# Down matrix and down bias of each expert tile through VectorE instead of TensorE

### What is the reference?

```python
# first mixture ("m2x" in the kernel)
h1 = jnp.einsum('bsd,edf->ebsf', x, W1) + b1[:, None, None, :]
h2 = jnp.einsum('bsd,edf->ebsf', x, W2) + b2[:, None, None, :]
h = h2 * jax.nn.silu(h1)
eo = jnp.einsum('ebsf,efd->ebsd', h, W3) + b3[:, None, None, :]
return jnp.einsum('bse,ebsd->bsd', comb, eo)
...
# second mixture ("m1x" in the kernel)
h = jax.nn.gelu(jnp.einsum('td,edh->eth', xf, W1), approximate=True)
y = jnp.einsum('eth,ehd->etd', h, W2)
out = jnp.einsum('etd,te->td', y, one_hot)
```

### What does the change do?

VectorE copies the down matrix of each tile from `down` to a ring of three (`wd`), picking it by a register that VectorE loads, and TensorE reads the ring at fixed addresses. The down bias is loaded once as a float32 row for each expert on all partitions; VectorE copies the tile's row to another ring (`bd`) and adds it where it moved the result out of PSUM before. TensorE's register loads and its product with the ones are gone, as are the three bf16 rows and the work that made them. In the second mixture only the matrix copy applies.

```diff
--- before.py
+++ after.py
@@ -1281,7 +1281,6 @@
         self.tri = st.sb("tri", [P, P])
         self.count = st.sb("count", [P, P])
         self.code = st.sb("code", [P, 2 * TILES + 3])
-        self.bf = st.sb("bf", [EXPERTS, D]) if biases is not None else None
         self.bias_rows = st.sb("bias_rows", [EXPERTS * self.KF, 2, P]) if biases is not None else None
         self.wload = st.sem("wload")
         self.params = st.sem("params")
@@ -1301,7 +1300,6 @@
         sp.dma_start(self.count[:, :], row(self.A["const_count"]).to_broadcast([P, P])).then_inc(self.params, 16)
         sp.dma_start(self.code[:, :], self.A["const_code"]).then_inc(self.params, 16)
         if self.biases is not None:
-            sp.dma_start(self.bf[:, :], self.biases[2]).then_inc(self.bias_in, 16)
             for n in range(2):
                 sp.dma_start(self.bias_rows[:, n, :], self.biases[n].rearrange("e (k f) -> (e k) f", f=P)).then_inc(self.bias_in, 16)
 
@@ -1311,7 +1309,7 @@
 
     name, top, biases, gated, NT, KF = ex.name, ex.top, ex.biases, ex.gated, ex.NT, ex.KF
     down = ex.down
-    rw, rb, tri, count, bf, params, bias_in = ex.rw, ex.rb, ex.tri, ex.count, ex.bf, ex.params, ex.bias_in
+    rw, rb, tri, count, params, bias_in = ex.rw, ex.rb, ex.tri, ex.count, ex.params, ex.bias_in
     with Stage(nc, name) as st:
 
         source = st.sb("source", [P, NT], U32)
@@ -1321,8 +1319,7 @@
         if biases is not None:
 
             bias_cols = st.sb("bias_cols", [P, 2, EXPERTS * KF])
-            bias_row = st.sb("bias_row", [3, EXPERTS, D], BF16)
-            ones_bf = st.sb("ones_bf", [3, P], BF16)
+            bias_row = st.sb("bias_row", [P, EXPERTS, D])
 
         with Stage(nc, name + "_r") as s:
             ones = s.sb("ones", [P, P])
@@ -1366,9 +1363,6 @@
             kept = s.sem("kept")
             dve_done = s.sem("dve_done")
             if biases is not None:
-                br = s.sb("br", [EXPERTS, D])
-                bp = s.sb("bp", [EXPERTS, 3, D], BF16)
-                bias_split = s.sem("bias_split")
                 bias_put = s.sem("bias_put")
                 psB = s.ps("psB", [P, 2, EXPERTS * KF])
                 bias_turned = s.sem("bias_turned")
@@ -1377,10 +1371,8 @@
                 def _(sp):
                     sp.dma_start(ex.tokens.rearrange("(p g) d -> p g d", p=P), tok[:, :, :]).then_inc(kept, 16)
                     if biases is not None:
-                        sp.wait_ge(bias_split, 1)
-                        for r in range(3):
-                            sp.dma_start(bias_row[r:r + 1, :, :], bp[:, r, :]).then_inc(bias_put, 16)
-                        sp.wait_ge(bias_put, 48)
+                        sp.dma_start(bias_row[:, :, :], ex.biases[2].rearrange("(a e) d -> a e d", a=1).to_broadcast([P, EXPERTS, D])).then_inc(bias_put, 16)
+                        sp.wait_ge(bias_put, 16)
                     sp.wait_ge(kept, 16)
 
                 @block.scalar
@@ -1400,7 +1392,7 @@
                         mm = pe.matmul(ps[:, EXPERTS * g:EXPERTS * (g + 1)], tokT[:, P * g:P * g + P], rw[:, :], start=True, stop=True)
                     mm.then_inc(logits, 1)
                     if biases is not None:
-                        pe.wait_ge(bias_in, 48)
+                        pe.wait_ge(bias_in, 32)
                         for n in range(2):
                             mm = pe.transpose(psB[:, n, :], ex.bias_rows[:, n, :], ident[0:EXPERTS * KF, 0:EXPERTS * KF])
                         mm.then_inc(bias_turned, 1)
@@ -1420,14 +1412,6 @@
                 def _(dve):
                     ch = Chain(dve, dve_done)
                     ch.tick(dve.memset(ones[:, :], 1.0))
-                    if biases is not None:
-                        ch.tick(dve.memset(ones_bf[:, :], 1.0))
-                        dve.wait_ge(bias_in, 48)
-                        hi, mid, lo = (bp[:, r, :] for r in range(3))
-                        ch.link(dve.tensor_copy(hi, bf[:, :]))
-                        ch.link(dve.tensor_tensor(br[:, :], bf[:, :], hi, ALU.subtract))
-                        ch.link(dve.tensor_copy(mid, br[:, :]))
-                        dve.tensor_tensor(lo, br[:, :], mid, ALU.subtract).then_inc(bias_split, 1)
                     dve.wait_ge(params, ex.PARAMS)
                     dve.wait_ge(logits, 1)
                     ch.link(dve.tensor_tensor(lg[:, :, :], ps[:, 0:TILES * EXPERTS].rearrange("p (g e) -> p g e", g=TILES), over(rb[:, :], TILES), ALU.add))
@@ -1526,14 +1510,17 @@
                     ch.link(dve.tensor_copy(source[:, :], repeat[:, :]))
 
         with Stage(nc, name + "_e") as s:
-            XR, WR, YR = 6, 4, 4
+            XR, WR, YR, DR = 6, 4, 4, 3
             KINDS = 2 if gated else 1
             xt = s.sb("xt", [P, XR, D])
             xtT = s.sb("xtT", [P, 3, P])
             w = s.sb("w", [P, WR, KINDS, FF])
             bias = s.sb("bias", [P, 3, 2, KF]) if biases is not None else None
+            bd = s.sb("bd", [P, DR, D]) if biases is not None else None
+            bd_ready = s.sem("bd_ready")
             act_out = s.sb("act_out", [P, 2, KF, P])
             hT = s.sb("hT", [P, 2, KF, P]) if gated else act_out
+            wd = s.sb("wd", [P, DR, KF, D])
             yo = s.sb("yo", [P, YR, D])
             psX = s.ps("psX", [P, 2, 512])
             psU = s.ps("psU", [P, 2, KF, P])
@@ -1549,6 +1536,7 @@
             act_ready = s.sem("act_ready")
             ACTS = KF if gated else 1
             h_ready = s.sem("h_ready") if gated else act_ready
+            down_ready = s.sem("down_ready")
             y_mm = s.sem("y_mm")
             y_ready = s.sem("y_ready")
             stored = [s.sem(f"stored{n}") for n in range(YR)]
@@ -1634,14 +1622,12 @@
                             mm.then_inc(gate_mm, 1)
 
                     def last_product(t):
-                        e = pe.value_load(eid[0:1, t:t + 1], min_val=0, max_val=EXPERTS - 1)
+                        pe.wait_ge(down_ready, t + 1)
                         pe.wait_ge(h_ready, ACTS * (t + 1))
                         if t >= 2:
                             pe.wait_ge(y_ready, t - 1)
                         for n in range(KF):
-                            mm = pe.matmul(psY[:, t % 2, 0:D], hT[:, t % 2, n, :], down[:, bass.ds(e, 1), n, :], start=(n == 0), stop=(n == KF - 1 and biases is None))
-                        if biases is not None:
-                            mm = pe.matmul(psY[:, t % 2, 0:D], ones_bf[:, :], bias_row[:, bass.ds(e, 1), :], start=False, stop=True)
+                            mm = pe.matmul(psY[:, t % 2, 0:D], hT[:, t % 2, n, :], wd[:, t % DR, n, :], start=(n == 0), stop=(n == KF - 1))
                         mm.then_inc(y_mm, 1)
 
                     for t in range(3):
@@ -1690,12 +1676,20 @@
                 @block.vector
                 def _(dve):
 
-                    def pick_bias(t):
+                    def pick(t):
                         e = dve.value_load(eid[0:1, t:t + 1], min_val=0, max_val=EXPERTS - 1)
-                        if t >= 3:
-                            dve.wait_ge(act_ready, KF * (t - 2))
-                            dve.wait_ge(h_ready, KF * (t - 2))
-                        dve.tensor_copy(bias[:, t % 3, :, :], bias_cols[:, :, bass.ds(KF * e, KF)]).then_inc(bias_ready, 1)
+                        if biases is not None:
+                            if t >= 3:
+                                dve.wait_ge(act_ready, KF * (t - 2))
+                                dve.wait_ge(h_ready, KF * (t - 2))
+                            dve.tensor_copy(bias[:, t % 3, :, :], bias_cols[:, :, bass.ds(KF * e, KF)]).then_inc(bias_ready, 1)
+                        if t >= DR:
+                            dve.wait_ge(y_mm, t - DR + 1)
+                        dve.tensor_copy(wd[:, t % DR, :, :].rearrange("p k d -> p (k d)"), down[:, bass.ds(e, 1), :, :].rearrange("p e k d -> p (e k d)")).then_inc(down_ready, 1)
+                        if biases is not None:
+                            if t >= DR:
+                                dve.wait_ge(y_ready, t - DR + 1)
+                            dve.tensor_copy(bd[:, t % DR, :], bias_row[:, bass.ds(e, 1), :].rearrange("p e d -> p (e d)")).then_inc(bd_ready, 1)
 
                     def hidden(t):
                         dve.wait_ge(gate_mm, t + 1)
@@ -1711,13 +1705,16 @@
                         dve.wait_ge(y_mm, t + 1)
                         if t >= YR:
                             dve.wait_ge(stored[t % YR], 16 * (t // YR))
-                        dve.tensor_copy(yo[:, t % YR, :], psY[:, t % 2, 0:D]).then_inc(y_ready, 1)
-
-                    if biases is not None:
-                        pick_bias(0)
+                        if biases is not None:
+                            dve.wait_ge(bd_ready, t + 1)
+                            dve.tensor_tensor(yo[:, t % YR, :], psY[:, t % 2, 0:D], bd[:, t % DR, :], ALU.add).then_inc(y_ready, 1)
+                        else:
```

(7 more changed lines are left out.)

### What does the profiler show before the change?

The page is one execution under the profiler, slowest core; times in us unless marked ns, Lnnn a source line. Parts: engine busy times, 40 slices in busy tenths (PEclk is TensorE's granted clock), DMA queues, the critical chain, the costliest instruction groups (busy, mean ns, idle before and its releaser), DMA issues. The chain is left out here.

```text
span 1313.3 us, 16936 instructions
## 1 busy us (share of the span) xinstructions
PE 965.6 (74%) x5225; PEld 476.2 (36%) x5225; DVE 937.7 (71%) x2008; ACT 765.6 (58%) x995; POOL 570.0 (43%) x490
## 2 busy tenths in 40 slices
PE   5886954799996369993756788888778886455375
PEld 2544342455553359992300011121111111144365
DVE  5676678688882634445789899999999999665301
ACT  4303666266666123441624999999999999721121
POOL 0004100022221046652357888878888788000363
PEclk9887977599998579997755555566665555755688
DMA  7000001131100046672242000010000100021245
GB/s 185 14 0 1 0 1 44 63 104 45 36 26 9 33 159 202 203 212 74 69 150 76 24 24 24 26 46 25 24 24 24 38 10 0 1 66 37 79 125 139
DMA packets 60936, 80.22 MB, mean 61 GB/s; under 512 B 15089, under 2 KB 38060, under 8 KB 60592
## 3 DMA queue, kind: packets, MB, share of 16 engines
q1 hardware_dynamic: 51856, 67.34, 17.4%
q0 software_dynamic: 3968, 8.13, 2.0%
q10 hardware_dynamic: 5024, 3.67, 0.9%
HBM read 63.57 MB, written 15.34 MB: 60 GB/s over the span
## 5 line engine op out<-in xcount | busy, mean ns | idle before, releaser
L2816 POOL TENSOR_TENSOR hb_t<-hb_t,hb_r 128x512 f32<-128x512 f32 x248 | 362.2, 1500 | 69.3 <-ACT hb_r L2626 67.8
L2829 DVE TENSOR_SCALAR hb_dpos<-hb_psR 128x1024 f32<-128x1024 f32 x128 | 155.7, 1217 | 23.1 <-PE hb_psR L2551 18.6
L2575 PE MATMUL hb_psO<-hb_t,ha_va 128*9 128x512 f32 x512 | 111.8, 972 | 60.9 <-ACT hb_t L2655 55.4
L2560 PE MATMUL hb_psR<-ha_q,ha_k 20*128 20x512 bf16 x256 | 126.1, 591 | 40.1 <-DVE hb_dpos L2829 40.1
L2837 DVE SCALAR_TENSOR_TENSOR hb_t<-hb_psR,hb_dpos 128x1024 f32<-128x1024 f32 x128 | 155.1, 1212 | 0.0
L2152 ACT ACTIVATE ga_att<-ga_psB 128x512 f32<-128x512 f32 (+3 forms) x256 | 100.8, 454 | 67.4 <-PE ga_psB L2078 47.5
L2551 PE MATMUL hb_psR<-ha_q,ha_k 78*128 78x512 bf16 x256 | 126.6, 597 | 8.4 <-DMA ha_k<-hsx 3.0
L2173 DVE TENSOR_REDUCE ga_nm<-ga_psA 128x1 f32<-128x128 f32 (+3 forms) x256 | 113.0, 485 | 21.6 <-PE ga_psA L2056 20.3
L2655 ACT ACTIVATE hb_t<-hb_t 128x4096 f32<-128x4096 f32 (+2 forms) x32 | 111.2, 3522 | 0.0
L2846 DVE SCALAR_TENSOR_TENSOR hb_r<-hb_t 128x1024 f32<-128x1024 f32 x64 | 103.2, 1612 | 0.0
L2023 POOL TENSOR_SCALAR_AFFINE_SELECT ga_att<-ga_att 128x512 f32<-128x512 f32 x48 | 30.5, 634 | 133.7 <-ACT ga_att L2152 133.7
(11 more groups left out here) (481 smaller groups left out, 2095.0 us busy)
## 6 DMA issues: line engine op xcount, KB each, us to landing
m2x_e_w<-in_L_ffn_W_dram SPq DMA_DIRECT2D x78, 256.0 KB
m1x_e_w<-in_L_ffn_W_dram SPq DMA_DIRECT2D x23, 256.0 KB
ga_q<-qx SPq DMA_DIRECT2D x48, 96.0 KB
ha_q<-hqx SPq DMA_DIRECT2D x48, 96.0 KB
ha_k<-hkx SPq DMA_DIRECT2D x48, 96.0 KB
hy_fwd<-in_const_fwd_dram SPq DMA_DIRECT2D x1, 2048.0 KB
f_down<-in_L_ffn_W_dram ACTq DMA_DIRECT2D x4, 512.0 KB, 4.4
hsx<-hp_aparts SPq DMA_DIRECT2D x6, 288.0 KB
```

What stands on the lines that cost most here:

```text
L2560: mm = pe.matmul(psR[:, side_slot(n), i, :], k[SIDE:SIDE + SROWS, it % 2, i0 + i, P * c:P * c + P], q[SIDE:SIDE + SROWS, it % 2, i0 + i, : ...
L2575: mm = pe.matmul(psO[32 * i:32 * i + VW, :], va[:, CH * (it // G) + c, HPG * (it % G) + i, :], t[:, (2 * it + form) % T_QUADS, 2 * half + ...
L2816: half_sum = pool.tensor_tensor(tt, tt, rr, ALU.add)
L2829: dve.tensor_scalar(dpos[:, n % 2, :], psR[:, dist_slot(n), :, :].rearrange("p i t -> p (i t)"), 0.0, None, ALU.max).then_inc(dpos_ready, 1)
```

### How long did it take before?

| | |
|---|---|
| time, median of 3 runs | 1295.57 us (1295.02 to 1296.13) |
| span of the profiled execution | 1313.3 us |
| TensorE busy | 965.6 us, 74% |
| VectorE busy | 937.7 us, 71% |
| ScalarE busy | 765.6 us, 58% |
| GpSimd busy | 570.0 us, 43% |
| down products, first mixture | start from 481.8 to 601.2 us, x39 tiles |
| down products, second mixture | start from 1240.6 to 1299.5 us, x23 tiles |

### What did the forecast say?

TensorE was taken to set the pace in the gated stage and GpSimd's transfers to bound the ungated one. 1295.6 - 11 (gated) - 3 (ungated) = 1281.6, said as 1282 us, range 1272 to 1293.

### Faster or slower?

Faster: a run takes 0.86% less time than it did.

| | before | after |
|---|---|---|
| time, median | 1295.3 us (1294.49 to 1296.13, 4 runs) | 1285.35 us (1281.38 to 1288.24, 4 runs) |
| ratio | | 0.9914, 95% interval 0.9896 to 0.9931 |
| span of the profiled execution | 1313.3 us | 1281.7 us |
| TensorE busy | 965.6 us | 947.0 us |
| VectorE busy | 937.7 us | 973.9 us |

The kernel became 10 us faster, inside the range of 1272 to 1293. The two profiled spans differ by 31.6 us, three times as much as the timed medians. The first experiment is about that difference.

What follows compares the result with a forecast made beforehand.

Steps and rivals of the forecast that it cites:

- The slot: Gated stage, TensorE: dropping the bias product saves 0.25 us x 39 tiles = 9.8 us, plus up to 3.9 us.
- The leak: Gated stage: with three engines so close, some of the 13.7 us leaks away, leaving 11 us.
- the 2.45 of 2.8 us that was estimated: Gated stage: VectorE with the added copies needs some 2.45 us per tile, below the 2.8 TensorE then wants.
- The strongest way to the other side: Both expert stages: VectorE's copies slow GpSimd's transfers to 3.27 us per tile, 18 us more, 1313 us; slower 0.12.
- The ungated stage: Second mixture: removing TensorE's expert-number loads frees up to some 10 us, bounded by GpSimd; taken as 3 us.
- the suspicion of held-back signals: Ungated stage: TensorE's loads of the expert number may hold back its signals; removing them frees up to some 10 us.
- GpSimd limits this stage: Ungated stage: GpSimd's 40 transfers need 40 x 1.29 = 51.6 us and bound the gain.
- The router: Router: bias splitting leaves VectorE, a 0.5 MB broadcast replaces it beside a long VectorE chain; effect nothing.
- The sum: Whole kernel: 1295.6 - 11 (gated) - 3 (ungated) = 1281.6, said as 1282 us; faster 0.81.

Runs made afterwards that it cites:

- The first experiment: The kernel before, unchanged, run again for a second trace: 1295.39 us, profiled span 1293.7 us.
- a second comparison: The changed kernel, unchanged, run again beside the kernel before: 1284.12 us against 1296.79 us, ratio 0.9905 (0.9888 to 0.9923).

### Why was the prediction right?

**What paid.** The change moves three things off TensorE: register loads, reads of the down matrix at a register's address, and a small bias product of three bf16 rows. Only the bias product mattered. With the bias part of the change alone (the addition on VectorE, no matrix ring, the register loads kept), the kernel took 1286.22 us against 1296.39 (ratio 0.9916), as good as the whole change at 0.9914. With the matrix ring in place and the bias product kept, it took 1297.67 us (1.0014). With the whole change and the register loads put back unused, it took 1285.66 us (0.9917).

**The slot.** The prediction took 0.25 us per tile from the step between two products' starts and up to 0.10 more from the longer product behind it. It was right in mechanism and size: the tile of the gated stage went from 3.14 to 2.79 us, 0.35 us x 39 tiles = 13.7 us, and the stage from 118.4 to 105.2 us between its first and last down product. TensorE is busy for 118.77 of 119.50 us there before and 105.67 of 106.50 after, at the full clock of 2.4 GHz in both, so all that leaves its queue leaves the time.

The Trainium skill ("TensorE: Matmul & The Clock Gate", section "Why this matters for your kernels") says that a single product over 32 rows takes as long as one over 128. No run here compares the two. What the runs show is that 3 rows of bf16 between float32 products cost 0.35 us.

**The leak.** The prediction let 2.7 of the 13.7 us leak away because three engines would be close to each other. That reason was wrong: the gated stage kept 13.2 us. VectorE had much more room than the 2.45 of 2.8 us that was estimated: with the matrix copied three times per tile instead of once the kernel still took 1285.02 us, the same as with it copied twice. The copy was taken at up to 0.69 us, the time of a two-tensor addition, and took 0.43 us, 0.34 to the next start. GpSimd was as close as estimated (0.99 + 0.97 us busy and 2 x 0.30 of issue for a pair of transfers, 2.56 of 2.79 us), and it stayed below TensorE's pace, so it cost nothing here.

The strongest way to the other side was that VectorE's copies slow GpSimd's transfers until GpSimd sets the pace. With one copy per tile they don't: the scatters take 1.033 us on average after and 1.028 before. The interference does exist, though, and shows once more copies are added: with three copies per tile the scatters took 1.189 us. Even that stayed under TensorE's pace.

**The ungated stage.** The prediction gave it 3 us. This step failed: with only that mixture changed the kernel took 1296.99 us against 1296.79 (ratio 1.0000, 0.9987 to 1.0014). It rested on a trace in which TensorE was busy for 49.65 of 64.00 us. That execution was unusual: its 23 tiles took 58.9 us where a second trace of the same kernel shows 44.4 us, and the pauses of 2.0 us before the down products were gone while the register loads were still there. In the first trace the other engines saw TensorE's products as done late, ScalarE 1.40 us behind the end of one where the second trace has 0.03, so the suspicion of held-back signals fits that execution; but the register loads alone don't bring it about, and what does stays open. The four later traces that have register loads on TensorE in this stage and the router's own choice of tokens show 44.4 to 45.4 us.

The prediction was right to say that GpSimd limits this stage, at its end: in the second trace its 46 transfers (the prediction counted the 40 in its stretch) follow each other from 1223.2 to 1281.8 us without a pause, 2.8 us beyond the start of the last down product. With the token loads taken from it (tiles then hold tokens in plain order) the kernel took 1292.45 us against 1296.63, 4.2 us less. Nor was it only GpSimd that hid a gain: with the register loads taken off TensorE as well, and the matrix ring in their place, it took 1291.11 us, 1.3 us less again, and the intervals overlap.

**The router.** The prediction put the change in the router's work at nothing. The traces agree within their spread: the first down product starts 478.1 us into the span before and 477.4 after.

**The sum.** 11 us of gain in the gated stage and 3 in the ungated one were forecast, 14 in all; 10.0 us came, and 12.7 in a second comparison. The gated stage gave 13.2 and the ungated one none. So the total is near for a partly lucky reason: a discount of 2.7 us that the gated stage didn't need stood against 3 us that the ungated stage didn't have.

Why the timed gain is 0.5 to 3.2 us less than the 13.2 of the stage stays open. In one pair of traces the attention between the mixtures is 2.2 us longer after, but that is no effect of the change as far as the traces go: the stretch from the last down product of the gated mixture to the ungated mixture's router takes 599.2 and 601.8 us in the two traces of the kernel before, and 598.5 to 601.7 in seven traces of kernels without the bias product. One difference that no experiment isolates goes with the change. The granted TensorE clock, as a mean over the execution, was at least 0.725 in 15 of the 52 executions of the kernel before that ran beside the experiments, and 0.722 or less in all 39 executions of kernels without the bias product. The 13.2 us at full clock that went would lower that mean by only 0.003, an estimate. Those 15 were 1.5 us shorter on average than the other 37, so by the same kind of estimate this is worth about 0.4 us.

### What carries over to other kernels?

Where one engine runs without a pause, price each small instruction on it by the distance between the starts of its neighbours, with it and without it, and not by its own row: 0.22 us in the row were 0.35 us of each tile. Try the parts of a change one by one, since here the dearer part (a 128x512 copy for each of 62 tiles) brought nothing and a bias addition in place of a copy that was there anyway, with a 128x128 copy for it, brought all. And before explaining idle time in a stage, take a second trace: the profiled execution can be one that the timed runs don't show, as a span of 1313.3 us beside a median of 1295.57 us tells.

### What did the runs show of the hardware that was not expected?

- A wait that the profile puts down to "issue" behind a register load on VectorE isn't a fixed price. It was 0.50 us per tile with one matrix copy, 0.27 to 0.40 with two, 0.18 or less with three.
- Register loads on TensorE, 39 of the 62 in a stage where it never pauses, cost nothing that these runs can see: ratio 0.9917 to before with them, 0.9905 and 0.9914 without, each with an interval of about 0.002 either way.
- GpSimd's indirect transfers of 128 rows each follow each other at 1.27 to 1.29 us (0.97 to 0.99 busy, 0.30 issue). In the ungated stage the backlog runs 2.8 us past the start of the last down product; with half of the transfers gone it was 1.2 us, and the kernel took 4.2 us less in all.
- VectorE's float32 128x512 copies left GpSimd's scatters alone at one per tile (1.03 us on average) and slowed them at three (1.19 us). The total didn't show it, since TensorE's pace still covered it.
